# A five-layer graph network in one kernel: the step that closes a layer, regrouped to five groups of five node tiles, with per-tile statistics, centred weights and the scaling done where ScalarE copies from PSUM

## What was changed

`finish` takes five groups of five tiles. Bias and residual are summed on GpSimd at the end of the attention stage (the ELU's constant -1 is folded in there for the third attention). VectorE makes the sum of a group, and the mean and variance of each tile with `bn_stats` and `bn_aggr`; ScalarE makes the square roots and the normalised rows. TensorE turns and projects the rows ahead of their normalisation: the weights have been centred (each column less its mean over the 256 rows), and the projected rows are multiplied by the reciprocal deviation as ScalarE copies them from PSUM. Turned tiles and products have four PSUM banks each, before two. Weights are loaded, multiplied and centred at the opening of the stage before. The minimum of the ELU is taken behind the exponential. Removed lines of `finish` are those shown above; of the new ones the core follows, with blank lines and allocations left out.

```diff
+TURNED = 4
...
+            if not project:
+                load_weights(sp, d, following, w_sb, att, w_in)
...
+                sum_columns(pe, cst, w_sb, loop_ps, w_formed, w_summed)
+                pe.wait_ge(w_centred, 2)
...
+                logit_weights(v, w_sb, att, prod, following["heads"], w_in, w_formed)
                 v.wait_ge(counted, 5)
                 v.wait_ge(iota_made, 1)
+                centre_columns(v, w_sb, loop_ps, w_summed, w_centred)
...
+def load_weights(sp, d, following, w_sb, att, w_in):
+    sp.dma_start(w_sb[:, :, 0:FEAT], d[following["w"]].rearrange("(k p) n -> p k n", p=P)).then_inc(w_in, 16)
+    for i, name in enumerate((following["a_src"], following["a_dst"])):
+        sp.dma_start(att[:, i, :], d[name].rearrange("(a f) -> a f", a=1).to_broadcast([P, FEAT])).then_inc(w_in, 16)
+def logit_weights(v, w_sb, att, prod, heads, w_in, formed):
+    v.wait_ge(w_in, 48)
+    v.memset(w_sb[:, :, FEAT:NTC], 0.0).then_inc(formed, 1)
     for i in range(2):
         for k in range(2):
+            v.tensor_tensor(prod[:, i, k, :], w_sb[:, k, 0:FEAT], att[:, i, :], ALU.mult).then_inc(formed, 1)
+    v.wait_ge(formed, 5)
     for i in range(2):
         for k in range(2):
+            v.tensor_reduce(w_sb[:, k, FEAT + 8 * i:FEAT + 8 * i + heads],
+                            prod[:, i, k, :].rearrange("p (h d) -> p h d", h=heads), AX.X, ALU.add).then_inc(formed, 1)
+def sum_columns(pe, cst, w_sb, to, formed, summed):
+    pe.wait_ge(formed, 9)
+    for k in range(2):
+        mm = pe.matmul(to[:, 0:NTC], cst[:, C_ONES:C_ONES + P], w_sb[:, k, :], start=(k == 0), stop=(k == 1))
+    mm.then_inc(summed, 1)
+def centre_columns(v, w_sb, sums, summed, centred):
+    v.wait_ge(summed, 1)
+    for k in range(2):
+        v.scalar_tensor_tensor(out=w_sb[:, k, :], in0=sums[:, 0:NTC], scalar=-1.0 / FEAT, in1=w_sb[:, k, :],
+                               op0=ALU.mult, op1=ALU.add).then_inc(centred, 1)
...
 def finish(...)
+        groups = [(i * GROUP, (i + 1) * GROUP) for i in range(GROUPS)]
+        ahead = lambda w: min(WINDOWS, max((group_of(w) + 1) * GROUP, w + 2), w + 3)
...
+            def turn(w):
+                pe.wait_ge(y_ready, group_of(w) + 1)
+                if w >= TURNED:
+                    pe.wait_ge(turned_out, w - TURNED + 1)
+                for k in range(2):
+                    mm = pe.transpose(turn_ps[w % TURNED][:, k * P:(k + 1) * P], y[:, w, k * P:(k + 1) * P],
+                                      cst[:, C_IDENT:C_IDENT + P])
+                mm.then_inc(turned, 1)
+            done = 0
+            for w in range(WINDOWS):
+                while done < ahead(w):
+                    turn(done)
+                    done += 1
+                pe.wait_ge(turned_out, w + 1)
+                if w >= TURNED:
+                    pe.wait_ge(h_taken, w - TURNED + 1)
+                for k in range(2):
+                    mm = pe.matmul(h_ps[w % TURNED][:, 0:NTC], xt[:, w % TURNED, k, :], w_sb[:, k, :],
+                                   start=(k == 0), stop=(k == 1))
+                mm.then_inc(h_done, 1)
...
+            def exp(i):
+                lo, hi = groups[i]
+                act.wait_ge(y_biased, i + 1)
+                act.activation(t[:, lo:hi, :], y[:, lo:hi, :], ACT.Exp).then_inc(exps_made, 1)
+            def root(i):
+                lo, hi = groups[i]
+                act.wait_ge(variances_made, i + 1)
+                act.activation(scale[:, lo:hi], scale[:, lo:hi], ACT.Sqrt).then_inc(roots_made, 1)
+            def take_turned(w):
                 act.wait_ge(turned, w + 1)
+                if w >= TURNED:
+                    act.wait_ge(h_done, w - TURNED + 1)
+                act.copy(xt[:, w % TURNED, :, :].rearrange("p k e -> p (k e)"), turn_ps[w % TURNED][:, 0:2 * P])\
+                    .then_inc(turned_out, 1)
+            def normalise(w):
+                act.wait_ge(scales_ready, group_of(w) + 1)
+                act.activation(x_new[:, w, :], y[:, w, :], ACT.Identity, bias=offset[:, w:w + 1], scale=scale[:, w:w + 1])\
+                    .then_inc(normed, 1)
             def take_h(w):
                 act.wait_ge(h_done, w + 1)
                 if norm:
+                    act.wait_ge(normed, w + 1)
+                    act.activation(nt[:, w, :], h_ps[w % TURNED][:, 0:NTC], ACT.Copy, scale=scale[:, w:w + 1]).then_inc(h_taken, 1)
+                else:
+                    act.copy(nt[:, w, :], h_ps[w % TURNED][:, 0:NTC]).then_inc(h_taken, 1)
+            if own_edge:
+                act.wait_ge(own_tops, 1)
+                act.activation(m[:, :], m[:, :], ACT.Exp).then_inc(own_weights, 1)
+                exp(0)
+            done = 0
+            for i, (lo, hi) in enumerate(groups):
+                if own_edge and i + 1 < GROUPS:
+                    exp(i + 1)
+                for w in range(lo, hi):
+                    while following and done < ahead(w):
+                        take_turned(done)
+                        done += 1
+                    if norm and w == lo:
+                        root(i)
+                    if norm:
+                        normalise(w)
+                    if following:
+                        take_h(w)
...
+            def messages(i):
+                lo, hi = groups[i]
+                yg = y[:, lo:hi, :]
+                if kind == "relations":
+                    for w in range(lo, hi):
+                        step = v.scalar_tensor_tensor(out=y[:, w, :], in0=sums_b[:, w, 0:FEAT], scalar=count[:, w:w + 1],
+                                                      in1=y[:, w, :], op0=ALU.mult, op1=ALU.add)
+                        if w < hi - 1:
+                            s.done(step)
+                    step.then_inc(y_ready, 1)
+                    return
+                s.done(v.tensor_tensor(heads_of(yg), heads_of(yg), per_head(c, lo, hi), ALU.mult))
+                if not own_edge:
                     s.settled(v)
+                    v.tensor_tensor(yg, yg, x[:, lo:hi, :], ALU.add).then_inc(y_ready, 1)
+                    return
+                tg = t[:, lo:hi, :]
+                s.done(v.tensor_tensor(heads_of(tg), heads_of(nt[:, lo:hi, 0:FEAT]), per_head(m, lo, hi), ALU.mult))
+                s.settled(v)
+                s.done(v.tensor_tensor(yg, yg, tg, ALU.add))
+                s.settled(v)
+                v.tensor_tensor(yg, yg, g["bias"][:, :].unsqueeze(1).to_broadcast([P, GROUP, FEAT]), ALU.add).then_inc(y_biased, 1)
+            def elu(i):
+                lo, hi = groups[i]
+                yg, tg = y[:, lo:hi, :], t[:, lo:hi, :]
+                v.wait_ge(exps_made, i + 1)
+                if norm:
+                    s.done(v.scalar_tensor_tensor(out=tg, in0=tg, scalar=1.0, in1=x[:, lo:hi, :], op0=ALU.min, op1=ALU.add))
                 else:
+                    s.done(v.tensor_scalar(tg, tg, 1.0, -1.0, ALU.min, ALU.add))
+                s.settled(v)
+                v.scalar_tensor_tensor(out=yg, in0=yg, scalar=0.0, in1=tg, op0=ALU.max, op1=ALU.add).then_inc(y_ready, 1)
+            def variances(i):
+                lo, hi = groups[i]
+                v.wait_ge(y_ready, i + 1)
+                for w in range(lo, hi):
+                    s.done(v.bn_stats(stats[:, w, :], y[:, w, :]))
+                s.settled(v)
+                for w in range(lo, hi):
+                    s.done(v.bn_aggr(moments[:, w, :], stats[:, w, :]))
+                s.settled(v)
+                v.tensor_scalar(scale[:, lo:hi], moments[:, lo:hi, 1], EPS, None, ALU.add).then_inc(variances_made, 1)
+            def scales(i):
+                lo, hi = groups[i]
+                v.wait_ge(roots_made, i + 1)
+                s.done(v.reciprocal(scale[:, lo:hi], scale[:, lo:hi]))
+                s.settled(v)
+                v.scalar_tensor_tensor(out=offset[:, lo:hi], in0=moments[:, lo:hi, 0], scalar=-1.0, in1=scale[:, lo:hi],
+                                       op0=ALU.mult, op1=ALU.mult).then_inc(scales_ready, 1)
+            messages(0)
+            for i in range(GROUPS):
+                if own_edge:
+                    if i + 1 < GROUPS:
+                        messages(i + 1)
+                    if norm and i:
+                        scales(i - 1)
+                    elu(i)
+                elif i:
+                    messages(i)
+                    scales(i - 1)
+                if norm:
+                    variances(i)
+            if norm:
+                scales(GROUPS - 1)
...
 def attention_edges(...)
             for t in range(RING):
                 load_turn(t, t)
                 load_hot(t, t)
+            if following:
+                load_weights(sp, d, following, w_sb, w_att, w_in)
...
+            if kind != "elu":
+                gp.wait_ge(residual_in, 16)
+                gp.wait_ge(bias_in, 16)
+                gp.wait_ge(weights_made, CHUNKS * 2)
+                for lo in range(0, WINDOWS, GROUP):
```

(133 more changed lines are left out.)

121 lines of the change are left out of this document (17 added, 104 removed).

## The computation

```python
def _layernorm(x, axis=-1, eps=1e-05):
    m = jnp.mean(x, axis=axis, keepdims=True)
    v = jnp.var(x, axis=axis, keepdims=True)
    return (x - m) / jnp.sqrt(v + eps)

def _L0_gnn_ref(feat, Wf, Wb, loop_weight, ...):      # relations: 2 * feat @ loop_weight + bias + both typed sums
    return s + m_forward + m_backward

def gat_conv(x, edge_index, W, att_src, att_dst, bias):    # layer 2, twice, each followed by elu
    h = (x @ W).reshape(n, HEADS, OUT_CH)
    a_src = jnp.sum(h * att_src, axis=-1)
    a_dst = jnp.sum(h * att_dst, axis=-1)
    ...                                  # softmax over the edges into a node, with one more self edge
    out = jax.ops.segment_sum(h[src] * alpha[:, :, None], dst, num_segments=n)
    return out.reshape(n, HEADS * OUT_CH) + bias

x = _layernorm(x + _L0_gnn_ref(...), axis=-1)
x = _layernorm(x + _L1_gnn_ref(...), axis=-1)   # attention, 8 heads, with edge attributes
x = _layernorm(x + _L2_gnn_ref(...), axis=-1)   # gat_conv, elu, gat_conv, elu
x = _layernorm(x + _L3_gnn_ref(...), axis=-1)   # attention, 8 heads
```

## Where the time went without the edit

| what | value |
|---|---|
| time, median of 3 runs | 4947.73 us (4944.04 to 4951.72) |
| the profiled execution | 4948.93 us, span 4947.1 us |
| PE / DVE / ACT / POOL busy | 3286.3 / 3460.2 / 817.3 / 2601.9 us |
| granted TensorE clock, mean | 0.812 |
| first gather of a stage behind its `finish` | 2839.29, 3526.69, 4257.79 us |

### Profiler output for the unedited kernel

The page is one execution under the profiler, slowest core; times in us unless marked ns, Lnnn a source line. Parts: engine busy times, 40 slices in busy tenths (PEclk is TensorE's granted clock), DMA queues, the critical chain, the costliest instruction groups (busy, mean ns, idle before and its releaser), DMA issues. The chain is left out here.

```text
span 4947.1 us, 60517 instructions
## 1 busy us (share of the span) xinstructions
PE 3286.3 (66%) x12578; PEld 1945.6 (39%) x12578; DVE 3460.2 (70%) x8208; ACT 817.3 (17%) x1737; POOL 2601.9 (53%) x2668
## 2 busy tenths in 40 slices
PE   7999899996666546767676546565366563365662
PEld 2444455554444334444444323333233332233331
DVE  6688766665555548788877757787477787487777
ACT  2222100003566422122221200000100001100000
POOL 4000277776777526535350077773377770477770
PEclk9999999998888767878787768777678786677776
DMA  5322466666666545535352256564466662466662
GB/s 180 141 99 94 139 205 201 202 197 185 197 194 195 155 125 141 145 99 146 104 135 68 73 174 195 174 194 106 135 184 194 178 186 61 136 194 184 187 179 66
DMA packets 417604, 760.53 MB, mean 154 GB/s; under 512 B 81714, under 2 KB 235765, under 8 KB 417177
## 3 DMA queue, kind: packets, MB, share of 16 engines
q0 software_dynamic: 127872, 354.77, 27.2%
q1 hardware_dynamic: 274820, 349.81, 21.5%
q10 hardware_dynamic: 14610, 52.65, 2.6%
HBM read 576.61 MB, written 180.29 MB: 153 GB/s over the span
## 5 line engine op out<-in xcount | busy, mean ns | idle before, releaser
L708 POOL DMA_INDIRECT rows<-dram_nodes,src_idx x1760 | 1690.1, 960 | 1421.2 <-POOLq L1078 544.6
L1631 PE MATMUL att_sum_ps<-rows,att_onehot 128*128 128x265 f32 (+1 forms) x3520 | 1171.7, 459 | 56.3 <-ACT rows L1673 31.6
L1837 DVE TENSOR_TENSOR acc<-acc,att_sum_ps 128x265 f32 (+1 forms) x1760 | 746.3, 424 | 169.9 <-PE att_sum_ps L1631 131.0
L874 POOL DMA_INDIRECT fwd_rows<-dram_rel_table_f,fwd_idx x440 | 433.1, 984 | 596.6 <-ACTq L745 462.9
L1822 DVE TENSOR_TENSOR rows<-rows,att_weight_ps 128x256 f32<-128x256 f32 x1760 | 716.4, 413 | 13.2 <-ACT att_weight_ps L1671 12.4
L1631 PEld LDWEIGHTS att_sum_ps<-rows,att_onehot 128*128 128x128 f32 x3520 | 598.5, 209 | 315.6 <-DVE rows L1822 119.7
L874 POOL DMA_INDIRECT bwd_rows<-dram_rel_table_b,bwd_idx x440 | 418.8, 952 | 147.7 <-issue 126.4
L922 PE MATMUL bwd_sum_ps<-bwd_rows,bwd_onehot 128*128 128x257 f32 x880 | 297.3, 496 | 206.4 <-DMA bwd_rows<-dram_rel_table_b,bwd_idx 196.2
L1526 PE MATMUL att_sum_ps<-att_nt_part,att_hot_t 128*128 x1320 | 238.0, 186 | 249.8 <-DVE rows L1822 122.6
L322 PE MATMUL group_out_ps<-group_w_f,rel_xt 128*128 128x512 f32 x800 | 372.7, 597 | 0.0
L895 PE MATMUL fwd_out_ps<-w_b,rel_xt 128*128 128x512 f32 x800 | 362.9, 597 | 14.1 <-DVE fwd_rows L977 14.1
(11 more groups left out here) (277 smaller groups left out, 4113.4 us busy)
## 6 DMA issues: line engine op xcount, KB each, us to landing
att_onehot<-dram_hot SPq DMA_DIRECT2D x440, 256.0 KB
att_hot_t<-dram_hot_t SPq DMA_DIRECT2D x440, 128.0 KB
dram_rel_table_f<-rel_stage ACTq DMA_DIRECT2D x100, 512.0 KB, 2.6
dram_rel_table_b<-rel_stage SPq DMA_DIRECT2D x100, 512.0 KB
dram_hot<-bwd_hot SPq DMA_DIRECT2D x110, 256.0 KB
rows<-dram_nodes,src_idx POOLq DMA_INDIRECT x1760, 3.1
dram_hot_t<-bwd_hot_t SPq DMA_DIRECT2D x110, 128.0 KB
rel_xt<-in_x_t SPq DMA_DIRECT2D x75, 128.0 KB, 2.2
```

Source lines behind the costliest of these rows:

```text
L708: gp.indirect_dma_start(out=rows[:, k % 2, t * STEP + j, 0:width], out_offset=None, in_=table, in_offset=bass.IndirectOffsetOnAxis(ap=idx[ ...
L874: gp.indirect_dma_start(out=rows[:, at * STEP + j, 0:FEAT], out_offset=None, in_=table, in_offset=bass.IndirectOffsetOnAxis(ap=idx[:, tile ...
L1631: pe.matmul(sum_ps[j][:, 0:width], onehot[:, t % RING, j, :], rows[:, half, t * STEP + j, 0:width], start=True, stop=True).then_inc(sum_ma ...
L1837: v.tensor_tensor(a, a, sum_ps[j][:, 0:width], ALU.add).then_inc(sum_taken, 1)
```

## Measured

Faster: a run takes 2.6% less time than it did.

The changed kernel takes 4818.93 us, the median of four runs (4807.57 to 4826.32), against 4946.85 us before, over four runs (4944.04 to 4951.72): a ratio of 0.9737, 95% interval 0.9718 to 0.9756, so 127.9 us less. The profiled execution has a span of 4818.7 us, 128.4 us under that of before.

What follows compares the result with a forecast made beforehand. The prediction took the five closing steps, 395.9 us, to count in full, paced by VectorE or TensorE; 144 us saved there less 14 us coming back gave net 130 us, so 4818 us, range 4780 to 4860.

Steps and rivals of the forecast that it cites:

- 144 had been summed: Savings in the five closing steps: 27, 37, 11, 40 and 29 us, together 144 us.
- That TensorE had begun only behind the first group's normalisation: In closing steps before the change, TensorE's 150 instructions, 33.8 to 41.1 us, begin only behind the first group's full normalisation.
- That the steps count in full: Nothing of neighbouring stages runs beside the five closing steps, so their 395.9 us together count in full.
- The estimates by step: Predicted lengths of the five closing steps after the change: 40, 43, 54, 72 and 42 us.
- That TensorE sets the pace of the first two steps: First closing step: TensorE's 35.5 us plus about 5; second: VectorE's 6.2 us per group under TensorE's 35.6, about 43.
- the supposed floor: TensorE's 35.5 us in the first closing step, to which about 5 us were added.
- That VectorE sets the pace of the fourth and the last step: Fourth closing step: 12.1 us per group, 61 with 11 around it; last: 33 us plus roots, scaling and store, 42.
- The 14 us to come back: Weights' products and centring at four openings, a few us each, and GpSimd's residual sums beside the last chunk: 14 us.
- The strongest way to slower: TensorE low in all closing steps, GpSimd's sums slowing VectorE by 80 us, openings exposing 40: 4986 us; slower 0.03.

## Looking back

### Why the prediction was right, and which of its steps missed

The prediction was 4818 us, faster, with 4780 to 4860 as range; 4818.93 was measured. The agreement to a microsecond is luck: the steps gave 138.5 us where 144 had been summed, and 10.1 us came back elsewhere in the profiles where 14 had been set.

**The main cause.** The 128 us come from the five steps between the stages, which became 138.5 us shorter (395.9 to 257.4 us). No single part carries all of it. The largest is the projection ahead of normalisation: with TensorE made to wait for the normalised rows again, the three steps that normalise and project grew by 20.2, 19.7 and 21.1 us, and the kernel by 53.0 us. Next is VectorE's shorter work: with the statistics made by whole-group passes the steps grew by 30.7 us, and with bias and residual added on VectorE by 14.4. In the last step, which projects nothing, one group in place of five cost 13.8 us. Each was put back alone, so they are not exact shares (in the last step they add up to more than its gain); set beside the gain of each step, in us, they fill most of it but in the third:

| step | before | after | gain | cost of projecting behind the normalisation | of statistics by whole-group passes | of bias and residual on VectorE | of one group in the last step |
|---|---|---|---|---|---|---|---|
| 1 | 67.2 | 43.1 | 24.1 | 20.2 | 3.1 | 0 | |
| 2 | 80.0 | 46.3 | 33.7 | 19.7 | 5.0 | 3.0 | |
| 3 | 65.2 | 54.6 | 10.6 | 0 | 0 | 0 | |
| 4 | 112.6 | 73.7 | 39.0 | 21.1 | 9.4 | 3.7 | |
| 5 | 70.9 | 39.7 | 31.2 | 0 | 13.3 | 7.7 | 13.8 |

The third step's 10.6 us were not touched by any run. By the two traces VectorE's last pass there ends 6.9 us sooner, without the forming of the weights (2.9 us) and with two passes for the ELU in place of three (11.6 us, before 16.1), and 3.6 us are saved behind it, where five tiles are left to project and not eight. No run put back the two PSUM banks (now four), or the forming of the weights in four of the steps. In the kernel before, the weights were formed on VectorE behind the first group, as here in the third step:

```profile
3475.44 1.43 DVE L1056 TENSOR_TENSOR fin_prod<-fin_w_sb,fin_att 128x256 f32<-128x256 f32 x4
3476.90 1.40 DVE L1060 TENSOR_REDUCE fin_w_sb<-fin_prod 128x4 f32<-128x256 f32 x4
```

The 61 us that projecting behind the normalisation cost hold two things that the run does not part: TensorE's later work, and ScalarE's queue, in which the next group's square root then stands behind the copies of the last (in the first step VectorE waited 28.8 us for roots, against 12.9).

**That TensorE had begun only behind the first group's normalisation** was right in the first step, where it began 27.3 us in; but the last 2.9 us of that were the forming of the weights, for which the estimates had no term there.

**That the steps count in full** was right: GpSimd, which gathers rows in the stages, is idle in all five, and the span follows their sum, 138.5 us less in them and 128.4 in the span.

**The estimates by step** were 40, 43, 54, 72 and 42 us; 43.1, 46.3, 54.6, 73.7 and 39.7 were measured. In the fourth two errors nearly cancel: VectorE's five groups take 57.6 us (5 x 11.5) where 61 had been set, and 16.1 us lie around them where 11 had been set, 7.2 of which are VectorE's waits for the roots of the last two groups.

**That TensorE sets the pace of the first two steps** was wrong, and this is the step of the argument that failed. It took TensorE's 35.5 us of before as a floor and added some ends, and it priced the scaling that it moved from VectorE to ScalarE at nothing there. In the trace it is ScalarE that has no gap: three operations per tile, 0.37, 0.60 and 0.49 us, from tile to tile 1.34 us as neighbours overlap, after which come the square roots; the two steps came out 3.1 and 3.3 us longer than estimated. When GpSimd made the normalised rows instead, the first step fell from 43.1 to 34.4 us and the second from 46.3 to 37.7, below the supposed floor or little above it: TensorE's busy time there is 31.2 and 30.6 us, so the 35.5 us of before had been no floor either. Its granted clock does not explain all of that (0.70 before, 0.92 in the changed kernel with 35.1 us, 0.89 and 0.91 in that run). In that run TensorE is busy without a gap from 1724 to 1752 us, so that in the first step it does set the pace once ScalarE is relieved; its products take 411 ns each on average there, 431 in the changed kernel. What makes them faster the runs leave open. The Trainium skill, "ScalarE: Activation LUTs", section "What ACT_TABLE_LOAD costs", has an activation with constant operands at 186 ns and 0.833 ns per column, with some 93 ns more for each per-partition operand; by it a scaled row of 256 columns with two such operands would take an estimated 585 ns. The trace agrees: 598 ns.

**That VectorE sets the pace of the fourth and the last step** held for the last, and for the fourth up to its last two groups. With the statistics by whole-group passes VectorE had 13.1 us more work in each; the last step grew by 13.3 us and the fourth by 9.4, the rest falling into its waits for ScalarE's roots. In the fourth step VectorE has no gap up to those waits, 11.5 us per group where 12.1 were predicted. With the normalised rows on GpSimd that step kept its length (73.7 and 74.3 us), but there GpSimd's own rows slowed down, so this alone does not show which engine sets the pace. The last step had been taken 2.3 us too long; a tile's statistics were priced at 0.40 us and measured 0.345, with 0.09 for the aggregation.

**The 14 us to come back**, set aside for forming the weights at the openings of four stages and for GpSimd's sums beside the last edges of a stage, were borne out at one opening only. For GpSimd's sums nothing was found: VectorE's two operations beside them in the last chunk (batch of edges) of the third attention stage took 415 and 426 ns, before 415 and 425; and with the sums gone the time outside the steps was 4554.5 us, while in the other five profiles with the changed stages it was 4546 to 4561 and in the two of the kernel before's stages 4547.5 and 4551.2. The Trainium skill, "SBUF — State Buffer", section "Who interferes with whom", says that VectorE meets GpSimd at their shared port when VectorE reads two operands from SBUF; here each of the two operations reads one of its operands from PSUM, and the trace agrees. For the openings the trace shows 4.9 us in the first attention stage: from the end of the step to the first sum 105.9 us before, 110.8 after; the other runs with this opening have 106.9 to 109.2, and the one with the smaller groups alone, which has the old opening, 103.1. In the other two attention stages it is 1.1 us more and 1.5 us less, and the relations stage ends no later (1719.80 us, before 1720.05). In the second attention stage, for one, VectorE comes later to the first chunk but still waits for its gathered rows, 15.55 us where it had waited 27.29 (before, then after):

```profile
2890.94 0.45 DVE L1735 TENSOR_TENSOR att_z<-rows,att_terms 128x160 f32<-128x160 f32 x1 [27.29 <-DMA rows<-dram_nodes,src_idx]
...
2839.03 0.45 DVE L1826 TENSOR_TENSOR att_z<-rows,att_terms 128x160 f32<-128x160 f32 x1 [15.55 <-DMA rows<-dram_nodes,src_idx]
```

The largest other piece of the 10.1 us, 7.2 us in the third attention stage behind its opening, lies in waits for gathered rows (39.2 us, before 28.8). That stage takes from 619 to 626 us in the eight profiles, 625.4 us with GpSimd's sums gone, so nothing ties the 7.2 us to the change; their cause stays open.

**The strongest way to slower**, TensorE at its low clock in all steps and GpSimd's sums slowing VectorE, did not come about: TensorE's granted clock in the first two steps rose from 0.70 to 0.92 and 0.89, and no slowing by the sums was found.

### What to carry to other kernels

A matrix product can run ahead of a normalisation when the mean is taken out of the weights and the deviation is applied at the copy out of PSUM; that was worth some 20 us in each of three steps here, together with the order on ScalarE that it allows, while making the groups smaller without it was worth nothing (ratio 0.9995). When work is moved from one engine to another, add up the new load of the receiving engine per tile, operation by operation: here 0.37 + 0.60 + 0.49 us on ScalarE had become the pace, and moving the scaled rows to GpSimd, which stood idle, took 8.8 and 8.6 us off two steps. A busy time read in one schedule is no floor for another: the same 150 instructions of TensorE took from 31.2 to 43.8 us in the first step.

### What the runs showed of the hardware that was not expected

With the projection behind the normalisation, TensorE waited 1.7 and 0.8 us in each group of the first step behind the first, and its granted clock, read in stretches of 4 us, went to and fro between 0.50 and 1.00 up to the end (0.59 from 1753 us, 0.98 from 1757, 0.50 from 1765); its 150 instructions took 43.8 us at 0.76 on average. In the changed kernel its waits behind the first group are 0.8 us at most, the clock stays at 1.00 from 1728 us on, and the same instructions took 35.1 us at 0.92. So in this step the waits cost twice, as idle time and as slower work behind them.

GpSimd's row of 256 columns with two per-partition operands takes 577 ns in the first step and 826 ns on average in the other two:

```profile
L1231 POOL TENSOR_SCALAR acc<-acc,fin_scale,fin_offset 128x256 f32<-128x256 f32 x50 | 40.6, 826 | 99.0 <-DVE fin_offset L1376 99.0
...
L1231 POOL TENSOR_SCALAR rel_acc<-nt,fin_scale,fin_offset 128x256 f32<-128x256 f32 x25 | 14.0, 577 | 31.7 <-DVE fin_offset L1376 31.7
```

The trace of that run shows where the difference lies. In the fourth step the five rows of a group take 5.09 us while VectorE works, and 2.70 us in the last group, when VectorE has done:

```profile
4078.09 5.09 POOL L1231 TENSOR_SCALAR acc<-acc,fin_scale,fin_offset 128x256 f32<-128x256 f32 x5 [39.77 <-DVE fin_offset L1376]
...
4122.10 2.70 POOL L1231 TENSOR_SCALAR acc<-acc,fin_scale,fin_offset 128x256 f32<-128x256 f32 x5 [2.16 <-DVE fin_offset L1376]
```

Of the first five, the two that overlap VectorE's passes over 1280 columns with two operands in SBUF take 1.72 and 1.77 us, the other three 0.55 us each beside the statistics; one of the two passes takes 1.73 us in place of 1.49. No run varied this alone. GpSimd's addition of a constant to 1280 columns took 3.44 us, longer than its addition of two tiles of that size, 2.90 us.
